# A decoder layer's tail: router rows and variance from a linear split, ahead of the memory reads

### What is the reference?

```
x = x + attn(layernorm(x), w_qkv, w_o)         # x: 4 x 512 x 512, 16 heads of 128
# cross attention to a memory of 64 tokens, with no projections
s = einsum('bsd,bmd->bsm', layernorm(x), mem) / sqrt(512)
s = where(mask, s, -1e30)
x = x + softmax(s) @ mem         # zero where no token of the memory is valid
# feed forward: a base matmul and a low-rank mixture with a router (16 experts, rank 16, 2 chosen)
u = layernorm(x)
h = silu(u @ rw1.T + rb1)                      # 64 wide
logits = h @ rw2.T + rb2 + gates
coeff = softmax of the two largest logits, 0 elsewhere
x = x + u @ W.T + bias + ((u @ A.T) * coeff) @ B
```

### What does the change do?

The first centred rows `c1` are transposed and split in two parts, and the second centred rows are `c1 + p @ (mem - mean)`. The memory is centred and transposed on the chip (in head 6), and its product with `xaw` and with itself is formed at the head of the tail (`memory_factors`). From it and from the scores come, by linearity, the variance of the second rows and their product with `xaw`, without the second rows themselves. The probabilities are normalised before they are transposed. The memory reads and the second transposes stand behind both tiles' rows; the hidden layer stands in rows and is transposed as such; the coefficients multiply the factors ahead of the transpose.

```diff
+ # head 6, ahead of project(Q, 7): and project(K, 7) waits for memT_split
+ for k in range(NK):
+     mm = nc.tensor.transpose(k_ps[:, k * M:(k + 1) * M], mem[:, k * P:(k + 1) * P], ident[0:M, 0:M])
...
- keep_warm(idle_ps, 3)
- keep_warm(idle_ps, 2 * (1 - t))
- mm = nc.tensor.matmul(ms_ps[t][:, 0:M], x1T[:, k, t * P:(t + 1) * P], memT[:, k], ...)
- keep_warm(idle_ps if t == 0 else vc_ps, 2)
- keep_warm(idle_ps, 3)
- keep_warm(idle_ps, 2 * (1 - t))
+ def memory_factors(of):                       # XM = 320 + 64 columns
+     for k in of:
+         for i, (fm, fx) in enumerate(((HI, HI), (HI, LO), (LO, HI))):
+             mm = nc.tensor.matmul(mx_ps[0:M, 0:XM], xaw_sp[:, fm, k, XW:XM], xaw_sp[:, fx, k], ...)
+ def memory_scores(t):                         # 1 + 8 + 4 products of 64 columns
+     pe.wait_ge(c1_hi, t + 1)
+     nc.tensor.matmul(ms_ps[t][:, 0:M], ones[0:1, :], pen_r[0:1, :], start=True, stop=False)
+     for k in range(NK):
+         part(k, HI, HI, False, False)
+         part(k, HI, LO, False, False)
+     pe.wait_ge(c1_split, t + 1)
+     for k in range(NK):
+         mm = part(k, LO, HI, False, k == NK - 1)
+ def rows(t, of):                              # XW = 320 columns
+     for k in of:
+         for i, (fc, fx) in enumerate(((HI, HI), (HI, LO), (LO, HI))):
+             nc.tensor.matmul(row_ps[t][:, 0:XW], c1T[:, fc, k, t * P:(t + 1) * P], xaw_sp[:, fx, k, 0:XW], ...)
+ def share_products(out_ap, t, rhs, start):    # shares: high x high, high x low, low x high
+     ...
+ def share_sums(t):                            # 66 columns; waits for mx_split, eT_hi, cross_ready
+ def share_rows(t):                            # 320 columns
+ def share_reads(t):                           # 512 columns, the memory reads
+ memory_factors(range(NK - 1))
+ first_centred_turn(0)
+ memory_factors(range(NK - 1, NK)).then_inc(mx_done, 1)
+ first_centred_turn(1)
+ keep_warm(out_ps[1], 1)
+ memory_scores(0)
+ rows(0, range(NK // 2))
+ memory_scores(1)
+ turn_shares(0)
+ rows(0, range(NK // 2, NK))
+ share_sums(0)
+ turn_shares(1)
+ share_rows(0)
+ share_sums(1)
+ rows(1, range(NK))
+ share_rows(1)
+ share_reads(0)
+ share_reads(1)
+ second_turn(0)
+ second_turn(1)
  base_high(0, range(NK // 2))
- (hidden factors, transposed rstd, first_factors(0), half of first_factors(1), logits, the rest)
+ (transposes of h_rows)
+ base_high(0, range(NK // 2, NK))
+ (logits)
  base_low(0)
- (transposes of coeff)
+ base_high(1, range(NK))
+ base_low(1)
+ base_high(2, range(NK // 2))
+ (transposes of wx)
+ base_high(2, range(NK // 2, NK))
+ base_low(2)
  (products with B)
...
+ # DVE, the tail from the first softmax on
+ memory_maximum(0)
+ low_part((mx_sp[:, LO, 0:XM], mx_sp[:, HI, 0:XM]), mx_ps[0:M, 0:XM], mx_split)
+ memory_probabilities(0)
+ score_sum(0)
+ memory_maximum(1)
+ shares_high(0)
+ shares_low(0)
+ memory_probabilities(1)
+ score_sum(1)
+ second_variance(0)
+ shares_low(1)
+ second_variance(1)
+ (z of both tiles, then)
+ second_centre(0)
+ nc.vector.scalar_tensor_tensor(h_rows[:, :, :], tanh_z[:, :, :], 1.0, z[:, :, :], ALU.add, ALU.mult)
+ second_centre(1)
```

More of the change, by code:

```diff
@@ L38, in decoder_half @@
     XW = A_xaw.shape[2]
+    XM = XW + M
     RH = XW - ER
@@ L48, in decoder_half @@
     CONST_HEAD = 3
+    MEM_HEAD = 6
     ctx = ExitStack()
@@ L89, in decoder_half @@
         W_sp = sb("W_sp", [P, 2, NK, D], f32r)
-        xaw_sp = sb("xaw_sp", [P, 2, NK, XW], f32r)
+        xaw_sp = sb("xaw_sp", [P, 2, NK, XM], f32r)
         BT_sp = sb("BT_sp", [P, 2, NA, D], f32r)
         bias_b = sb("bias_b", [P, D])
[L93 to L96, removed]
+        mx_sp = sb("mx_sp", [M, 2, XM + M], f32r)
+        z = sb("z", [P, NTO, RH])
+        tanh_z = sb("tanh_z", [P, NTO, RH])
+        h_rows = sb("h_rows", [P, NTO, RH])
         hT = sb("hT", [RH + 1, OWN])
[L98 to L101, removed]
+        wx = sb("wx", [P, NTO, ER])
+        wxT_sp = sb("wxT_sp", [P, 2, NTO, ER], f32r)
+        p_sums = sb("p_sums", [P, NTO, M])
+        rb1_b = sb("rb1_b", [P, RH])
         warm = sb("warm", [P, 1])
@@ L123, in decoder_half @@
         rw2T = sb("rw2T", [RH + 1, NE])
-        rb1 = sb("rb1", [RH, 1])
-        half_rb1 = sb("half_rb1", [RH, 1])
+        mem_mean = sb("mem_mean", [M, 1])
+        cross = sb("cross", [P, NTO])
+        square2 = sb("square2", [P, NTO])
+        var2_eps = sb("var2_eps", [P, NTO])
+        mean2 = sb("mean2", [P, NTO])
         rb2_b = sb("rb2_b", [P, NE])
@@ L212, in decoder_half @@
         tail_turned = sem("tail_turned")
-        x1_copied = [sem(f"x1_copied{t}") for t in range(NTO)]
+        mem_centred = sem("mem_centred")
+        memT_done = sem("memT_done")
+        memT_hi = sem("memT_hi")
+        memT_split = sem("memT_split")
+        mx_done = sem("mx_done")
+        mx_hi = sem("mx_hi")
+        mx_split = sem("mx_split")
+        c1_hi = sem("c1_hi")
+        c1_split = sem("c1_split")
         mem_hi = sem("mem_hi")
@@ L223, in decoder_half @@
         x2_split = sem("x2_split")
-        rrow_done = sem("rrow_done")
-        rrow_ready = sem("rrow_ready")
-        hid_done = sem("hid_done")
+        p_ready = sem("p_ready")
+        with_memory = sem("with_memory")
+        cross_ready = sem("cross_ready")
+        mean2_ready = sem("mean2_ready")
+        c2_ready = sem("c2_ready")
+        rows_ready = sem("rows_ready")
+        rows_done = sem("rows_done")
+        h_ready = sem("h_ready")
+        hT_done = sem("hT_done")
         z_ready = sem("z_ready")
@@ L417, in _ @@
             inverse_roots(mem_scale[:, :], var_eps[:, 0:NTO], rstd_ready)
-            pool.wait_ge(var_ready, NTO + 3)
-            inverse_roots(rstd[:, 0:NTO], var_eps[:, 0:NTO], rstd_ready)
             for t in range(NTO):
-                pool.wait_ge((first_centred, second_centred)[t], 2)
+                pool.wait_ge(var_ready, NTO + 3 + t)
+                inverse_roots(rstd[:, t:t + 1], var2_eps[:, t:t + 1], rstd_ready)
+            for t in range(NTO):
+                pool.wait_ge(rows_ready, t + 1)
                 nc.gpsimd.tensor_tensor(x_rows[:, t], x_rows[:, t], bias_b[:, :], ALU.add).then_inc(biased, 1)
@@ L576, in _ @@
             out_projection(LAST)
[L579 to L583, removed]
-            keep_warm(idle_ps, 3)
-            for t in range(NTO):
+            def memory_factors(of):
+                for k in of:
+                    for i, (fm, fx) in enumerate(((HI, HI), (HI, LO), (LO, HI))):
+                        mm = nc.tensor.matmul(mx_ps[0:M, 0:XM], xaw_sp[:, fm, k, XW:XM], xaw_sp[:, fx, k],
+                                              start=(k == 0 and i == 0), stop=(k == NK - 1 and i == 2))
+                return mm
@@ L586, in _, with first_centred_turn @@
+            def first_centred_turn(t):
                 pe.wait_ge((first_centred, second_centred)[t], 1)
                 turn_tile(score_ps[t], centred[:, t]).then_inc(tail_turned, 1)
-                keep_warm(idle_ps, 2 * (1 - t))
-            for t in range(NTO):
-                pe.wait_ge(x1_copied[t], 1)
-                for k in range(NK):
-                    mm = nc.tensor.matmul(ms_ps[t][:, 0:M], x1T[:, k, t * P:(t + 1) * P], memT[:, k],
-                                          start=False, stop=(k == NK - 1))
-                mm.then_inc(ms_done, 1)
@@ L596, in _, with part @@
-            for t in range(NTO):
-                keep_warm(idle_ps if t == 0 else vc_ps, 2)
-                pe.wait_ge(mem_e_ready, t + 1)
+            def memory_scores(t):
+                def part(k, fc, fx, start, stop):
+                    return nc.tensor.matmul(ms_ps[t][:, 0:M], c1T[:, fc, k, t * P:(t + 1) * P],
+                                            xaw_sp[:, fx, k, XW:XM], start=start, stop=stop)
+                pe.wait_ge(c1_hi, t + 1)
+                nc.tensor.matmul(ms_ps[t][:, 0:M], ones[0:1, :], pen_r[0:1, :], start=True, stop=False)
+                for k in range(NK):
+                    part(k, HI, HI, False, False)
[3 more added lines that the diff above has]
+                    mm = part(k, LO, HI, False, k == NK - 1)
+                mm.then_inc(ms_done, 1)
@@ L599, in _, with turn_shares @@
+            def rows(t, of):
+                for k in of:
+                    for i, (fc, fx) in enumerate(((HI, HI), (HI, LO), (LO, HI))):
+                        nc.tensor.matmul(row_ps[t][:, 0:XW], c1T[:, fc, k, t * P:(t + 1) * P], xaw_sp[:, fx, k, 0:XW],
+                                         start=(k == 0 and i == 0), stop=False)
+            def turn_shares(t):
+                pe.wait_ge(p_ready, t + 1)
                 nc.tensor.transpose(eT_ps[t][0:M, 0:P], mem_e[:, t], ident[:, :]).then_inc(eT_done, 1)
-            for t in range(NTO):
+            def share_products(out_ap, t, rhs, start):
@@ L601, in _ @@
                 at = slice(t * P, (t + 1) * P)
-                pe.wait_ge(eT_hi[t], 1)
[L603 to L607, removed]
-            keep_warm(idle_ps, 3)
-            for t in range(NTO):
```

(203 more changed lines are left out.)

130 lines of the change are left out of this document (58 added, 72 removed).

### What did one profiled run look like?

The page is one execution under the profiler, slowest core; times in us unless marked ns, Lnnn a source line. Parts: engine busy times, 40 slices in busy tenths (PEclk is TensorE's granted clock), DMA queues, the critical chain, the costliest instruction groups (busy, mean ns, idle before and its releaser), DMA issues.

```text
span 223.9 us, 4345 instructions; the slowest of 8 cores (222.5 to 223.9 us)
## 1 busy us (share of the span) xinstructions
PE 215.5 (96%) x1114; PEld 181.2 (81%) x1114; DVE 142.9 (64%) x324; ACT 121.6 (54%) x275; POOL 137.7 (61%) x146
## 2 busy tenths in 40 slices
PE   7599999999999999999999999999999999998995
PEld 6389888888888888888888888888888888676884
DVE  2475776575757665757884747474747477468473
ACT  2345776464646565656475656575656555155110
POOL 2426576767686979696978686868697924010500
PEclk9999999999999999999999999999999999999999
DMA  5944405784918060605050506050501010000002
GB/s 130 285 147 142 143 1 97 206 202 165 258 46 247 36 190 0 187 0 192 1 189 3 188 1 188 1 192 1 187 13 37 1 49 0 0 0 3 1 4 94
DMA packets 7609, 21.42 MB, mean 96 GB/s; under 512 B 1632, under 2 KB 2016, under 8 KB 7456
## 3 DMA queue, kind: packets, MB, share of 16 engines
q1 hardware_dynamic: 7296, 21.13, 31.6%
q10 hardware_dynamic: 288, 0.00, 0.1%
HBM read 20.61 MB, written 0.52 MB: 94 GB/s over the span
## 4 chain that ended last, share of the span: by engine, by line
PE 89%; DMA 3%; DVE 2%; ACT 2%; issue 1%; SPq 0%; POOL 0%; DVEq 0%; ACTq 0%; POOLq 0%
PE score_ps L458 19%; PE q_ps L429 6%; PE q_ps L430 6%; PE k_ps L430 6%; PE k_ps L429 6%; PE q_ps L431 6%; PE k_ps L431 6%; PE out_ps L429 3%; PE out_ps L430 3%; PE out_ps L431 3%; PE vc_ps L431 3%; PE vc_ps L430 3%; PE vc_ps L429 3%; DMA w_raw<-in_w_first 3%; PE k_ps L452 1%
## 5 line engine op out<-in xcount | busy, mean ns | idle before, releaser
L353 POOL TENSOR_TENSOR w_sp<-w_raw,w_sp 128x512 fp32r<-128x512 f32 x47 | 62.9, 1342 | 9.3 <-ACT w_sp L709 6.1
L886 DVE TENSOR_REDUCE negm<-score_ps 128x1 f32<-128x512 f32 x63 | 43.1, 690 | 33.8 <-PE score_ps L458 33.7
L743 ACT ACTIVATE E<-score_ps,negm 128x512 f32<-128x512 f32 x63 | 43.3, 691 | 25.6 <-DVE negm L886 25.4
L458 PE MATMUL score_ps<-qk 128*128 128x512 f32 x189 | 48.4, 391 | 0.0
L458 PEld LDWEIGHTS score_ps<-qk 128*128 128x128 f32 x189 | 34.4, 188 | 6.7 <-issue 0.2
L709 ACT ACTIVATE w_sp<-w_raw 128x512 fp32r<-128x512 f32 x48 | 30.0, 625 | 5.9 <-DMA w_raw<-in_w_first 5.9
L905 DVE SCALAR_TENSOR_TENSOR acc<-E,rz,acc 128x256 f32<-128x256 f32 x45 | 26.2, 582 | 8.2 <-DVE rz L893 8.2
L350 POOL TENSOR_TENSOR acc_sp<-acc,ones 128x256 fp32r<-128x256 f32 x15 | 9.2, 614 | 28.4 <-DVE acc L905 28.4
L429 PE MATMUL q_ps<-xT,w_sp 128*128 128x512 f32 x60 | 23.5, 392 | 0.0
L430 PE MATMUL q_ps<-xT,w_sp 128*128 128x512 f32 x60 | 23.5, 392 | 0.0
L431 PE MATMUL q_ps<-xT,w_sp 128*128 128x512 f32 x60 | 23.3, 389 | 0.0
(11 more groups left out here) (212 smaller groups left out, 422.4 us busy)
## 6 DMA issues: line engine op xcount, KB each, us to landing
w_raw<-in_wqkv SPq DMA_DIRECT2D x15, 768.0 KB, 5.8
wo_raw<-in_wo SPq DMA_DIRECT2D x16, 256.0 KB, 3.5
x_rows<-in_x SPq DMA_DIRECT2D x4, 256.0 KB, 5.1
W_raw<-in_WT SPq DMA_DIRECT2D x1, 1024.0 KB, 8.1
w_raw<-in_w_first SPq DMA_DIRECT2D x3, 256.0 KB, 7.6
xaw_raw<-in_xaw SPq DMA_DIRECT2D x1, 640.0 KB, 6.6
BT_raw<-in_BT SPq DMA_DIRECT2D x1, 512.0 KB, 5.8
bias_b<-in_bias SPq DMA_DIRECT2D x1, 256.0 KB, 4.7
```

Source lines behind the costliest of these rows:

```text
L353: return nc.gpsimd.tensor_tensor(dst, src, hi.bitcast(fp32), ALU.subtract)
L458: return nc.tensor.matmul(score_bank(h, t)[:, :], qk[:, h % 2, 0, fq, t * P:(t + 1) * P], qk[:, h % 2, 1, fk, :], start=start, stop=stop)
L743: nc.scalar.activation(E[:, h % 2, t], score_bank(h, t)[:, :], ACT.Exp, bias=negm[:, h % 2, t:t + 1], accum_out=zsum[:, h % 2, t:t + 1])\
L886: nc.vector.tensor_reduce(negm[:, h % 2, t:t + 1], score_bank(h, t)[:, :], AX.X, ALU.max, negate=True).then_inc(max_ready, 1)
```

### How long did it take before?

| | |
|---|---|
| median of 3 runs | 225.26 us (225.14 to 229.28) |
| the profiled execution's own time | 225.54 us |
| its span on the slowest core | 223.9 us (222.5 to 223.9 over the cores) |
| granted TensorE clock, all cores | 0.999 to 1.000 |
| busy: PE, DVE, ACT, POOL | 96%, 64%, 54%, 61% |
| chain that ended last | PE 89%, DVE 2%, ACT 2%, issue 1% |
| PE busy, 186 to 224 us (the last projections and the tail) | 34.12 of 38.00 us |

### What was expected?

PE was taken to bound the tail at clock 1.00, barring stalls by a short chain. The tail's 23.1 against 22.9 us (+0.2) and head 6 (+0.5) gave 226.0, less 0.4 for small products: 225.6 us, range 223.6 to 227.4.

### Did it help?

The edit cost 2.0% of the run time.

The changed kernel takes 229.91 us (median of 4 runs, 228.48 to 230.30) against 225.20 us; the ratio is 1.0202, with a 95% interval of 1.0155 to 1.0248. It is slower by 4.7 us.

The account below looks back on a forecast made before the run.

Parts of the forecast that it names:

- granted clock of 1.00: Behind the last output projection: PE's clock was taken as 1.00 throughout, with no time added for a fall.
- 13 of the 14 warm-ups of the tail: Tail: thirteen warm-ups counted as removed work; the 14 of about 0.23 us each (3.2 us) were said to fill waits.
- The work of PE in the new tail: From the last projection to the B products: PE's work summed to about 20.8 us without waits.
- 2.3 us of waits: Tail: about 1.0 us behind the second softmax half, 0.8 us for centring behind the reads, 0.5 us of single gaps.
- The two penalty and score groups: Tail: 26 small score products added at about 0.11 us each, 2.9 us in all.
- taken off 0.4 us: Tail: small products may run under 0.11 us each, which lowered the forecast from 226.0 to 225.6 us.
- The 24 row products of 320 columns: Tail: added PE work, 0.145 us each, 3.5 us in all.
- the twelve memory factors: Tail: added PE products of 384 columns, about 0.17 us each, 2.0 us in all.
- The cost of the added transposes in head 6: Head 6, ahead of the tail: added transposes cost PE 0.5 us.
- The router's place: Tail: logits come later than 211.65 us, behind half the base, but shorter work behind them without xa factors cancels that.
- The inverse root: Old tail: a wait of 0.71 us on POOL, with the maximum and exponential behind it.
- The strongest way to miss: Tail: small fp32r products at half of 0.12 us, softmax hidden under row products; 1.5 to 2 us less, ending at 223.8 us.

### Why was the prediction wrong?

The prediction was 225.6 us, a near tie, with a range of 223.6 to 227.4 us; the kernel took 229.91 us, 4.7 us more than before.

**The main cause is TensorE's clock, which the prediction did not have in its sum.** It took the granted clock of 1.00 over from the kernel before. The tail is the stretch behind the last output projection, and a warm-up is a dummy matmul of 512 columns whose result is not used. The change removed 13 of the 14 warm-ups of the tail, and the prediction booked them as work that goes. The new tail still has waits of PE, the longest recorded as 0.40 us, between short groups of matmuls around the sums over the softmax shares. In the profiled run the granted clock fell from 1.00 to 0.50 there, from 2.4 to 1.2 GHz, on six of eight cores, for about 3.5 us on four of them and about 10 us on cores 2 and 5. The way from the end of the projection to the last products, those with B, is 24.3 us at full clock, 25.7 to 25.8 after a short fall and 27.4 after a long one, and the slowest core sets the time. With eight warm-ups put back into the waits, and nothing else changed, the kernel took 226.9 us (ratio to the kernel before 1.0081, 1.0048 to 1.0113), and none of 24 cores fell below 0.998. That is 3.0 of the 4.7 us. On cores 2 and 5 the clock fell at 201.5 us, ahead of these waits and of all eight warm-ups; that the fall there was absent with the warm-ups is not their doing as far as is shown. The Trainium skill, "TensorE: Matmul & The Clock Gate", section "A second HAM failure mode: psum-queue depth-cycling", describes a kernel in which PE idles very briefly between groups of matmuls, often enough to make the clock swing between its two levels. The traces here agree on four cores: with the waits bare the clock fell to 0.50 behind them, and with the waits filled it stayed at 1.00.

**The rivals.** That the schedule alone is to blame falls with the run with eight warm-ups, since it had more to do and was faster. That the score products of 64 columns starve the array falls as the main cause: at 256 columns, with the waits left bare, the kernel took 230.57 us. That any wait will do falls too: four warm-ups around the share sums held the clock of the tail at 1.00 on all eight profiled cores, four around the second transposes left falls on six of eight profiled cores, from 203.5 us on (232.08 us). And the kernel before shows the same: without its own warm-ups all 32 cores dropped to 0.963 to 0.985, and it took 228.1 us instead of 225.1.

**The work of PE in the new tail was put at 20.8 us with 2.3 us of waits; the work was put too low.** At full clock the tail to the B products took 24.3 us, not 23.1, against 22.9 before. PE is recorded idle for 1.4 of these 24.3 us (busy 22.91 of 24.29 us on core 1). The waits have more room than that, since the eight warm-ups, some 1.8 us of work, fitted in for 0.1 us. With the forecast's 2.3 us of waits the work would be 22.0 us, by the recorded busy time it is 22.9: it was put 1.2 to 2.1 us too low, and the waits up to 0.9 us too high. Three terms make up 1.0 us of that. The two penalty and score groups took 3.4 us (2 × (0.22 + 1.46)), put at 2.9: a product of 64 columns costs 0.12 us, as much as one of 256 before. The forecast had even taken off 0.4 us in case these products ran under 0.11 us each, and that went the wrong way. The 24 row products of 320 columns took 3.9 us (0.16 each), put at 3.5, and the twelve memory factors 2.1 us (1.56 + 0.53), put at 2.0. The rest was not taken apart. So the schedule lost 1.4 us in the tail where 0.2 was forecast.

**The cost of the added transposes in head 6 was right:** 0.6 us against 0.5, 0.39 for the transposes and 0.2 for the wait behind them. With the tail's 1.4 that makes 2.0, and 1.8 was measured with the clock held by the eight warm-ups.

**The router's place was right in kind, but it did not cancel.** The prediction had the router's logits come later, with less work behind them, and called that a tie. Counted from the end of the last projection, the logits stand at 19.5 us (215.03 on core 1), against 16.3 us before (211.65 on core 3): 3.3 us later. The B products follow 4.75 instead of 6.65 us behind them: 1.9 us less. That leaves the loss of 1.4 us, and not a tie. The inverse root that cost 0.71 us on the old chain did leave it, so the idea worked as meant; it saved less than the added products cost.

**The strongest way to miss was sought on the side of faster, in cheaper small products and a softmax hidden under the row products (223.8 us).** The small products were not cheaper. The danger lay on the side of slower, given 0.04, and the clock was not named there either.

Open: the early fall, near 201.5 us on two cores of one profile, with PE recorded busy before it. It was not seen in any of the other five profiled runs of the new tail (40 cores). Three of these, with eight warm-ups and with either four, have the same instructions as the changed kernel up to that point, so nothing changed in them accounts for its absence; what starts it is not shown. How much of the 3.0 us belongs to such early falls is not known either, since only one run of the changed kernel has a trace.

### What carries over to other kernels?

Treat a warm-up matmul in a wait as a part of the schedule, not as slack: before counting it as saved, ask what PE does in its place, and if the answer is a series of waits, fill them where they lie, ahead of the place where the clock falls. Here that was worth 3.0 us for eight dummy matmuls. On several cores, compare cores at full clock with cores below it in one and the same run; that splits a result into schedule and clock before any experiment. A reordering that shortens a dependency chain has to pay for its extra products at their real price, and a narrow product can cost as much as one four times as wide.

### What did the runs show of the hardware?

- Waits of PE recorded as no more than 0.40 us each came ahead of falls: on core 7 of the profiled run of the changed kernel PE was busy for 4.08 of the 5 us from 201 to 206 us, and just behind them the clock went to half. They do not force a fall: core 3 was busy for the same 4.08 us there and stayed at 1.00, and the tail of the kernel before kept 1.00 with a wait of 0.57 us.
- With four dummy matmuls around the share sums the clock of the tail stayed at 1.00 on all eight profiled cores; with four some 6 us later it fell on six of eight.
- Where the clock falls varies from core to core and from run to run: between 201.5 and 208 us in one profile, not at all on two cores. A half clock lasted about 3.5 us on four cores and 10 us on two, with PE recorded busy for nearly all of it.
- Twelve matmuls of 64 columns took 1.46 us and twelve of 256 columns 1.63 us.
